# GpSimd builds the placement matrices of the shared column between its gathers, in place of VectorE

**Profile.** One profiled execution on the slowest core, in us unless ns is written; L12 is line 12 of the kernel. 1 busy time (PEld: TensorE's weight loads), 2 busy tenths in 40 slices (PEclk: granted clock), 3 DMA queues, 4 the chain that ended last, 5 costly groups with the idle time before them and its releaser, 6 DMA issues.

```text
span 787.0 us, 13063 instructions
## 1 busy us (share of the span) xinstructions
PE 573.8 (73%) x2756; PEld 378.6 (48%) x2757; DVE 674.1 (86%) x2670; ACT 561.9 (71%) x679; POOL 450.8 (57%) x397
## 2 busy tenths in 40 slices
PE   0686568867787768777787778877787777877776
PEld 0672235545455545544455445444454554545455
DVE  8834889989899888989989898998889989899875
ACT  1799977777677777777777776777777777678610
POOL 3002576666665665666656666566665765656661
PEclk9989888878887887878878787878878878788875
DMA  8999999999999999999999999999999999999410
GB/s 257 416 328 325 418 412 413 412 416 415 416 414 413 417 413 415 414 416 414 415 415 414 419 412 414 414 414 416 414 415 411 415 415 416 413 404 415 151 35 19
DMA packets 69042, 299.09 MB, mean 380 GB/s; under 512 B 11939, under 2 KB 29476, under 8 KB 36258
## 3 DMA queue, kind: packets, MB, share of 16 engines
q1 hardware_dynamic: 47522, 277.17, 87.1%
q0 software_dynamic: 12288, 17.55, 6.4%
q10 hardware_dynamic: 9216, 4.20, 1.8%
HBM read 298.78 MB, written 8.52 MB: 390 GB/s over the span
## 4 chain that ended last, share of the span: by engine, by line
DMA 44%; PE 25%; DVE 11%; ACT 9%; issue 8%; POOL 1%; DVEq 1%; ACTq 0%; SPq 0%; POOLq 0%
DMA adj_ring<-in_adj_dram 44%; PE words L1194 8%; PE summed L1231 7%; ACT edge L524 5%; DVE edge L733 3%; PE words L1183 3%; PE small L1216 2%; ACT edge L530 2%; PE summed L1228 2%; DVE work L917 2%; PE summed L1232 1%; PE words L1156 1%; DVE work L851 1%; DVE stats L690 1%; DVE share_more L905 1%
## 5 line engine op out<-in xcount | busy, mean ns | idle before, releaser
L476 POOL DMA_INDIRECT near_all<-table,index x320 | 368.0, 1150 | 161.4 <-issue 161.4
L524 ACT ACTIVATE edge<-adj_ring 128x2048 bf16<-128x2048 f32 x128 | 243.8, 1906 | 42.4 <-DMA adj_ring<-in_adj_dram 22.6
L1194 PE MATMUL words<-edge,eye_bits 128*128 128x512 bf16 x1024 | 269.1, 402 | 3.4 <-ACT edge L530 3.4
L530 ACT ACTIVATE edge<-edge 128x2048 bf16<-128x2048 bf16 x128 | 244.4, 1910 | 4.0
L733 DVE TENSOR_SCALAR edge<-adj_ring 128x2048 bf16<-128x2048 f32 x128 | 158.9, 1242 | 15.3 <-DMA adj_ring<-in_adj_dram 15.1
L1194 PEld LDWEIGHTS words<-edge,eye_bits 128*128 128x128 bf16 x1024 | 100.8, 112 | 141.5 <-issue 54.9
L482 POOL DMA_INDIRECT near_all<-table,index x64 | 76.0, 1188 | 157.3 <-issue 122.0
L1216 PE MATMUL small<-child_more,work 128*128 128x44 f32 x128 | 31.6, 342 | 160.4 <-DVE work L851 160.4
L1231 PE MATMUL summed<-work,eye 128*128 128x128 f32 x640 | 136.0, 391 | 1.0 <-DVE work L921 1.0
L1231 PEld LDWEIGHTS summed<-work,eye 128*128 128x128 f32 x640 | 127.0, 297 | 1.2 <-DVE work L921 1.2
L1216 PEld LDWEIGHTS small<-child_more,work 128*128 128x128 f32 x128 | 24.8, 242 | 164.8 <-DVE child_more L845 164.8
(11 more groups left out here) (103 smaller groups left out, 771.1 us busy)
## 6 DMA issues: line engine op xcount, KB each, us to landing
adj_ring<-in_adj_dram SPq DMA_DIRECT2D x256, 1024.0 KB, 17.9
near_all<-table,index POOLq DMA_INDIRECT x384, 5.7
table<-near_all SPq DMA_DIRECT2D x4, 1056.0 KB, 11.3
out_dram<-out_stage ACTq DMA_DIRECT2D x64, 64.0 KB
att_all<-in_L_gnn_att_weight_dram SPq DMA_DIRECT2D x1, 128.0 KB, 3.1
w_aug<-in_L_gnn_weight_dram SPq DMA_DIRECT2D x1, 64.0 KB, 2.0
x_all<-in_x_dram SPq DMA_DIRECT2D x4, 0.5 KB, 9.8
table<-mean_stage SPq DMA_DIRECT2D x1, 0.5 KB
```

The lines of the kernel that those rows point to most:

```text
L476: pool.indirect_dma_start(near[k][:, s, :], None, table, bass.IndirectOffsetOnAxis(ap=index[k][:, s:s + 1].bitcast(U32), axis=0), bounds_c ...
L524: nc.scalar.activation(edge[b][:, q * CHUNK:(q + 1) * CHUNK], adj_ring[:, b * CHUNKS + q, :], ACT.Sign) \
L530: nc.scalar.activation(edge[b][:, q * CHUNK:(q + 1) * CHUNK], edge[b][:, q * CHUNK:(q + 1) * CHUNK], ACT.Relu).then_inc(edges_by_scalar, 1)
L1194: done = nc.tensor.matmul(words[b][:, h * BANK:(h + 1) * BANK], eye_bits[:, c, :], edge[b][:, at:at + BANK], start=False, stop=(c == BITS ...
```

**Starting point.**

| | before |
|---|---|
| time, median of 3 | 787.91 us (786.94 to 788.57) |
| profiled execution, its time and its span | 788.9 us, 787.0 us |
| busy: TensorE, VectorE, ScalarE, GpSimd | 573.8, 674.1, 561.9, 450.8 us |
| moved by DMA | 299.09 MB, mean 380 GB/s |
| granted TensorE clock, mean | 0.816 |
| first fetch of GpSimd for tile 1, for tile 63 | starts at 84.79 us, at 761.09 us (10.91 us in a step) |

**Task.**

```python
h = jnp.maximum(_layernorm(x, axis=-1), 0.0)                    # x: 8192 x 128
wh = jnp.matmul(h, weight).reshape(n, 4, 32)
logit_parent = jnp.einsum('nhf,hf->nh', wh, a_src)
logit_child = jnp.einsum('nhf,hf->nh', wh, a_dst)
e = jax.nn.leaky_relu(logit_parent[:, None, :] + logit_child[None, :, :], 0.2)
att = jax.nn.softmax(jnp.where(adj[..., None] > 0, e, -9e15), axis=1)
out = x + jnp.einsum('njh,jhf->nhf', att, wh).reshape(n, -1)
```

**Modification.** VectorE no longer makes `ends_after`, `to_edge` and `to_row`. GpSimd makes `to_edge` of tile t in three operations (two comparisons and a product) after the fetch of the edge column and the first two fetches of tile t, and `to_row` of tile t-2 in one operation after the last fetch of tile t. One more 128 x 128 scratch matrix is used (`starts_upto`). `gather` is run for one more step at the end. TensorE, ScalarE and the loads are not touched, and the waits of TensorE on `to_edge_made` and `to_row_made` stay.

```diff
--- before.py
+++ after.py
@@ -48,6 +48,7 @@
     TAKING = 3
     ATTENDED = 5
     SUMMED = 6
+    SHOWN = 2
     SENT = 6
     PIECES = 4
     SET = TILES // PIECES
@@ -156,6 +157,7 @@
         to_edge = [work[k % 2][:, FETCHED + k // 2, :] for k in range(LISTS)]
         to_row = [work[b][:, FETCHED + 2, :] for b in range(2)]
         ends_after = work[0][:, FETCHED + 3, :]
+        starts_upto = work[1][:, FETCHED + 3, :]
         out_stage = [sb(f"out_stage{b}", [P, D], F32) for b in range(2)]
 
         w_aug = sb("w_aug", [P, AUG], F32)
@@ -470,9 +472,9 @@
             pool.wait_ge(table_sent, 16 * PIECES)
             pool.wait_ge(mean_sent, 16)
 
-            def fetch(t, k):
-
-                for s in range(OWN):
+            def fetch(t, k, slots):
+
+                for s in slots:
                     pool.indirect_dma_start(near[k][:, s, :], None, table,
                                             bass.IndirectOffsetOnAxis(ap=index[k][:, s:s + 1].bitcast(U32), axis=0),
                                             bounds_check=MEAN_ROW, oob_is_err=False).then_inc(gathered[k], 16)
@@ -483,21 +485,42 @@
                                         bass.IndirectOffsetOnAxis(ap=index[k][:, SLOTS:DECODED].bitcast(U32), axis=0),
                                         bounds_check=MEAN_ROW, oob_is_err=False).then_inc(edge_gathered[of], 16)
 
+            def make_to_edge(t, b, k):
+                wait_apart(pool, begin_kept, t + 1)
+                nc.gpsimd.tensor_scalar(ends_after, place[:], surplus[b], begin[b], ALU.subtract, ALU.is_lt) \
+                    .then_inc(ends_compared, 1)
+                nc.gpsimd.tensor_scalar(starts_upto, place[:], begin[b], None, ALU.is_ge).then_inc(ends_compared, 1)
+                wait_apart(pool, ends_compared, 2 * t + 2)
+                nc.gpsimd.tensor_tensor(to_edge[k], starts_upto, ends_after, ALU.mult).then_inc(to_edge_made, 1)
+
+            def make_to_row(t, k):
+                wait_apart(pool, edge_recorded, t + 1)
+                wait_apart(pool, tile_summed, t - 1)
+                nc.gpsimd.tensor_scalar(to_row[k % 2], place_one[:], edge_owner[k], None, ALU.is_equal) \
+                    .then_inc(to_row_made, 1)
+
             def gather(i, r):
                 t, k, _ = at(i, r)
-                wait_apart(pool, index_ready, t + 1)
-                wait_apart(pool, product_made, t - LISTS + 1)
-                if not (isinstance(t, int) and t == 0):
-                    fetch_edge(k, (k - 1) % LISTS)
+                shown, sk, _ = at(i, r, SHOWN)
+                if is_tile(t) or t == TILES:
+                    wait_apart(pool, index_ready, t + 1)
+                    wait_apart(pool, product_made, t - LISTS + 1)
+                    if not (isinstance(t, int) and t == 0):
+                        fetch_edge(k, (k - 1) % LISTS)
                 if is_tile(t):
-                    fetch(t, k)
+                    fetch(t, k, range(0, 2))
+                    make_to_edge(t, k % 2, k)
+                    fetch(t, k, range(2, OWN))
+                if is_tile(shown):
+                    make_to_row(shown, sk)
 
             for r in range(LISTS):
                 gather(0, r)
             with pool.Fori(1, TILES // LISTS) as i:
                 for r in range(LISTS):
                     gather(i, r)
-            gather(TILES // LISTS, 0)
+            for r in range(SHOWN):
+                gather(TILES // LISTS, r)
 
 
         @block.scalar
@@ -827,17 +850,6 @@
                 nc.vector.tensor_scalar(index[k][:], code_or[:], float(-(EXP_ONE << POS_BITS)), None, ALU.add) \
                     .then_inc(index_ready, 1)
 
-            def compare_ends(t, b):
-
-                dve.wait_ge(begin_kept, t + 1)
-                nc.vector.tensor_scalar(ends_after, place[:], surplus[b], begin[b], ALU.subtract, ALU.is_lt) \
-                    .then_inc(ends_compared, 1)
-
-            def make_to_edge(t, b, k):
-                dve.wait_ge(ends_compared, t + 1)
-                nc.vector.scalar_tensor_tensor(to_edge[k], place[:], begin[b], ends_after, ALU.is_ge, ALU.mult) \
-                    .then_inc(to_edge_made, 1)
-
 
             def spread_child_out(t, k, before):
 
@@ -845,11 +857,6 @@
                 nc.vector.scalar_tensor_tensor(child_more[:], slot_of[:].unsqueeze(2).to_broadcast([P, MORE, H]),
                                                edge_begin[k], near[k][:, OWN:FETCHED, D:ROW].to_broadcast([P, MORE, H]),
                                                ALU.is_equal, ALU.mult).then_inc(child_spread_out, 1)
-
-            def make_to_row(t, k):
-                wait(dve, tile_summed, t - 1)
-                nc.vector.tensor_scalar(to_row[k % 2], place_one[:], edge_owner[k], None, ALU.is_equal) \
-                    .then_inc(to_row_made, 1)
 
             def over_slots(per_head):
                 return per_head.unsqueeze(1).to_broadcast([P, SLOTS, H])
@@ -935,7 +942,6 @@
                 finding, taking, attending = is_tile(listed), is_tile(taken_of), is_tile(attended)
                 if attending:
                     spread_child_out(attended, ak, before)
-                    make_to_row(attended, ak)
                 if taking:
                     take_surplus(taken_of, tk, fb)
                 if finding:
@@ -979,12 +985,8 @@
                     make_shares(attended)
                 if converting:
                     convert(t, b, 2 * n + k // 2, VECTOR_CHUNKS[0:1])
-                if finding:
-                    compare_ends(listed, fb)
                 if attending:
                     pick_shares(attended, ak)
-                if finding:
-                    make_to_edge(listed, fb, fk)
                 if attending:
                     sum_edge_share(attended)
                 if converting:
```

**Forecast.** The adjacency stream bounds the kernel before (DMA share 1.02); after, a loop of 15.0 us replaces the 10.91 us step, adding 246 us over some 60 steps, less a little for the first: 1028 us, range 970 to 1065 us.

**After the run.** New time over old: 1.489, so slower.

The changed kernel takes 1172.16 us (median of 4 runs, 1171.02 to 1172.89), against 787.42 us for the kernel before: a ratio of 1.489, 95% interval 1.485 to 1.493.

A forecast was written before the change was run, and what follows sets the result against it.

The forecast's parts named there:

- the price of the four operations on GpSimd: In GpSimd's run of a step: four operations with their waits estimated at 1.6 us, from a 0.28 us operation of this size.
- What sets the time now: Loop over one step from VectorE's index through fetches, to_row, return_child and add_more_logits to the next index: 15.0 us.
- VectorE's relief: VectorE gives up three operations, about 1 us in a step of 10.91 us; buys nothing while the adjacency stream sets the pace.
- The other terms: Rest of the loop: index to first fetch 0.97 us, six fetches 8.5, to_row to return_child's result 0.6, add_more_logits to index 3.3.
- The fetches with their gaps: GpSimd's six fetches in a step, from 410.69 to 419.22, put at 8.5 us.
- the way from `to_row` to VectorE: From to_row to the result of return_child, put at about 0.6 us.
- the last piece: On VectorE, from add_more_logits (416.87) to the end of the next index (420.17), put at 3.3 us.
- The loop by to_edge: The second loop, through to_edge: claimed shorter, about 13 us, and hidden behind the loop through to_row.

**Why the direction was right and the time too low.**

The kernel became slower by 49%, from 787 to 1172 us; forecast were 1028 us, within 970 to 1065 us. The direction and the mechanism held; one term of the sum, the price of the four operations on GpSimd, was far too small.

**What sets the time now: right.** The main cause is a loop that closes over a single step. `to_row` is made after the last of six fetches; the fetches wait for VectorE's index; the index stands behind `add_more_logits` in VectorE's order, which waits for `return_child`, which waits for `to_row`. In the trace a turn of this loop, from the index done at 605.37 us to the next, takes 17.20 us: 1.06 us from the index to the first fetch, 12.22 us of GpSimd's run, 0.81 us to the result of `return_child`, 3.11 us to the next index. Runs show that for this loop it is the place and not the amount of work. With `to_edge` left on VectorE and only `to_row`, 0.62 us, made by GpSimd after the fetches, the kernel took 1001.60 us; with that same operation at the start of GpSimd's run it took 788.17 us, the time of the kernel before. With all four operations on GpSimd, moving `to_row` to the start gave 996.57 us, and moving `to_edge` there as well 921.91 us.

**VectorE's relief is worth nothing: right.** The adjacency stream had set the pace, with a DMA share of 1.02. VectorE's busy time fell by 28.8 us over the span. The run that moves only `to_row`, 0.28 us in a step, to the start of GpSimd's run closes no loop and has a ratio of 1.000 (0.9986 to 1.0014). No run gives VectorE the whole relief of about 1 us in a step without either a loop or a longer run of GpSimd, so this is shown for 0.28 us of it.

**What four operations cost GpSimd: wrong, and this is the step that failed.** The forecast put 1.6 us for them with their waits, from an operation of the prologue on the same 128 x 128 elements that took 0.28 us. That row was no fit: it selects by position, reads no scalar of each partition, and ran with nothing of note beside it. In the step of 17.20 us they took 3.65 us (`to_edge`, from 610.35 to 614.00) and 0.63 us (`to_row`), 4.28 us together; in the mean of all tiles it was 3.67 us. Two causes share the 2.7 us by which this step exceeded the forecast, 1.1 us and 1.6 us:

- The operations cost more by themselves. Undisturbed, the comparison with two scalars takes 0.81 us, the ones with one scalar 0.60 and 0.63 us, the product 0.45 us after a wait of 0.18 us: 2.67 us, 1.1 us more than the 1.6 us forecast. VectorE had needed about 0.97 us for all of its three (345, 350 and 279 ns).
- VectorE's large operations hold GpSimd up. The first comparison took 0.80 to 0.84 us in the 10 of 62 executions (100 to 1140 us) that met neither the conversion nor the large product of VectorE, 1.23 to 1.37 us in the 19 that began during the product and 2.41 or 2.42 us in the 32 that began during the conversion and met the product too; the one left took 1.68 us. In the step of 17.20 us it took 2.42 us, 1.6 us more than undisturbed. Made one fetch later, it took 856 ns in the mean in place of 1790 ns.

The Trainium skill ("SBUF — State Buffer", section "Who interferes with whom") says that VectorE and GpSimd share a pair of ports as an exclusive lock, and that VectorE takes it in its two-port modes, and with two SBUF inputs against a GpSimd operation that reads SBUF. By that rule a comparison that starts during the conversion (f32 to bf16, one input) would wait for its end and could then be caught by the product (two inputs). The trace agrees for these large operations: the comparison of 2.42 us ended at 612.77, 0.71 us after the product (done at 612.06), and those that began during the product ended about 0.8 us after it, which is nearly their free time of 0.81 us. It does not agree for two short operations of VectorE that also read two SBUF inputs (0.28 us and 0.28 to 0.39 us): they ran over the comparison in the same steps, and it took at most 0.83 or 0.84 us where it met them alone. The conversion was lengthened too, 1.64 us where it is 1.23 us undisturbed; it had begun while the fetch ahead of the comparison was still running on GpSimd. No run here changed the mode of VectorE's operations, so the lock itself is not shown, only that the lengthening goes with the overlap and moves with it.

**The other terms: small errors that nearly cancel.** The fetches with their gaps took 7.9 us in that step where 8.5 us had been put, the way from `to_row` to VectorE 0.8 us for 0.6 us, the last piece 3.1 us for 3.3 us, the first 1.06 us for 0.97 us. Together the turn is 17.2 us for 15.0 us. The mean step is 16.93 us, as in some steps less of the comparison is held up. Over 62 steps, 1.93 us each (16.93 less the 15.0 us of the forecast) make about 120 us, and the time from the last step's first fetch to the end grew by 9 us where no growth had been put. The rest of the 144 us between forecast and time is that the forecast counted 60 such steps and took a little off for the first ones.

**"The loop by to_edge is shorter, about 13 us, and hides": right in order, low in size.** This loop runs from the index over three fetches and `to_edge` to `record_edges`, and over `take_surplus` in the next step to the next index. With `to_row` moved to the start of GpSimd's run the other loop is cut, and the mean step is 14.24 us. The same under-priced operations are in it.

**What the forecast did not see:** behind both loops stands a third limit. With both matrices made ahead of the fetches, GpSimd hardly waits for an index, and its run of 12.9 us (8.3 us for fetches, 4.1 us for the matrices, gaps) is itself longer than the old step of 10.9 us. In the few steps in which VectorE held up none of the matrices (2.5 us for them) it was 11.3 to 11.7 us, so most of the excess goes with the hold-up, and some of it with the work alone. In all, some 250 us of the 385 us go with the place, in one order of undoing them, and about 135 us with the work and with what VectorE holds up. Not all that the first move gained was waiting: with `to_row` at the start of GpSimd's run the first comparison met less of VectorE's work and took 803 ns in the mean in place of 1790 ns, while the six fetches took 0.42 us longer.

**What to carry to other kernels.**

Before work is moved to an engine with idle time, follow its result: if the new producer stands behind something that waits for this step's output, and the consumer stands ahead of the next such output, the step becomes the length of that loop as soon as it is longer than what set the step before, however idle the engines are. Move it into the engine's idle time ahead of its wait; here that turned 1001.60 us into 788.17 us with one call moved. And price an operation on GpSimd from a row of the same kind of operation beside the same neighbours, with room for being held up by VectorE; here the easy operation of the prologue (0.28 us) was cheaper than each of the four (0.45 to 0.81 us undisturbed).

**What the runs showed of the hardware.**

- GpSimd on 128 x 128 f32, undisturbed: a comparison with one scalar for each partition 0.60 to 0.63 us, two chained operations with two scalars 0.80 to 0.84 us, a product of two tensors 0.45 us. The product with two tensor inputs was the cheapest, which I had not expected; VectorE's comparisons took 0.28 and 0.35 us in the kernel before.
- An indirect fetch takes GpSimd 1.00 us and a gap of 0.30 us, and up to 2.1 us where it met VectorE's conversion and large product (2.08 us in the kernel before). Moving the comparison out of that overlap moved much of the loss into the fetches and `to_row`: 0.93 us gained, 0.56 us given back.
- In the stretch from 400 to 600 us TensorE was busy for 105 us in place of 153 us, and the mean granted clock was 0.70 of 2.4 GHz in place of 0.81, both means between its levels of 1.2 and 2.4 GHz, so the lower level held for more of the time. With it a matmul of `return_child`, which is a part of the loop, took 417 ns in the mean in place of 342 ns.
